# Last attention layer: shift and maximum in one VectorE pass per head, subtraction on GpSimd, one exponent per group

**Trace summary.** One profiled execution on the slowest core, in us unless ns is written; L12 is line 12 of the kernel. 1 busy time (PEld: TensorE's weight loads), 2 busy tenths in 40 slices (PEclk: granted clock), 3 DMA queues, 4 the chain that ended last, 5 costly groups with the idle time before them and its releaser, 6 DMA issues. The chain is left out here.

```text
span 1062.4 us, 21806 instructions
## 1 busy us (share of the span) xinstructions
PE 956.8 (90%) x7141; PEld 794.8 (75%) x7141; DVE 668.0 (63%) x1755; ACT 563.2 (53%) x1592; POOL 419.6 (39%) x477
## 2 busy tenths in 40 slices
PE   6968898799999999997999999999788788888789
PEld 5734556599998989975999999998578565665468
DVE  3277887556556665575565556557784677667492
ACT  2357775454455544532544554554341688888640
POOL 2188974502202222035022112200432897776360
PEclk9879999899999999998999999999899899999899
DMA  3420001101001110010011000000410000000001
GB/s 112 128 81 1 2 1 52 50 31 41 11 30 39 39 39 10 31 40 20 22 40 35 16 30 10 0 0 1 144 38 2 1 1 2 2 2 2 1 1 40
DMA packets 30579, 30.47 MB, mean 29 GB/s; under 512 B 2955, under 2 KB 29478, under 8 KB 30502
## 3 DMA queue, kind: packets, MB, share of 16 engines
q1 hardware_dynamic: 29158, 28.34, 8.7%
q10 hardware_dynamic: 1344, 1.15, 0.3%
HBM read 28.43 MB, written 1.05 MB: 28 GB/s over the span
## 5 line engine op out<-in xcount | busy, mean ns | idle before, releaser
L1530 ACT ACTIVATE la_probs<-bank,la_nmax 128x129 f32<-128x129 f32 x256 | 92.1, 365 | 227.0 <-DVE la_nmax L1610 227.0
L1618 DVE COPY la_probsT<-bank 128x256 f32<-128x256 f32 x128 | 53.8, 420 | 156.4 <-PE bank L1423 156.4
L1313 POOL CAST la_wo_hi<-la_wo_raw 128x512 fp32r<-128x512 f32 x16 | 11.0, 685 | 348.5 <-PE bank L89 348.3
L87 PE MATMUL bank<-la_wo_hi,la_o_lo 128*128 128x256 f32 x256 | 82.6, 323 | 1.2 <-DVE x L1641 1.2
L2276 ACT ACTIVATE at_probs<-at_masked,at_nmax 128x128 f32<-128x128 f32 x256 | 82.0, 407 | 2.7 <-DVE at_nmax L2355 2.7
L1626 DVE TENSOR_SCALAR la_probs_n<-la_probs,la_rinv 128x129 f32<-128x129 f32 x256 | 79.8, 355 | 4.5
L1436 PE MATMUL bank<-la_probsT,la_v 128*128 128x128 f32 x512 | 79.4, 278 | 2.9 <-DVE la_o_lo L1634 2.4
L1409 PE MATMUL bank<-la_kT,la_qT 128*128 128x130 f32 x512 | 78.9, 276 | 1.9 <-ACT la_qT L1514 1.0
L87 PE MATMUL bank<-la_w_hi,ctx_lo 128*128 128x256 f32 x256 | 72.4, 283 | 1.6 <-ACT la_v L1521 1.6
L863 POOL TENSOR_TENSOR a_masked<-a_masked,a_nmax 128x512 f32<-128x512 f32 x64 | 65.3, 1040 | 19.8 <-DVE a_nmax L1058 18.1
L89 PE MATMUL bank<-la_w_hi,ctx_hi 128*128 128x256 f32 x256 | 72.4, 283 | 0.0
(11 more groups left out here) (300 smaller groups left out, 2949.4 us busy)
## 6 DMA issues: line engine op xcount, KB each, us to landing
la_w_raw<-in_L_xattn_wq SPq DMA_DIRECT2D x16, 256.0 KB, 2.9
la_w_raw<-in_L_xattn_wk SPq DMA_DIRECT2D x16, 256.0 KB, 3.2
la_w_raw<-in_L_xattn_wv SPq DMA_DIRECT2D x16, 256.0 KB, 3.6
la_wo_raw<-in_L_xattn_wo SPq DMA_DIRECT2D x16, 256.0 KB, 2.7
L_xattn_w_fc<-in_L_xattn_w_fc SPq DMA_DIRECT2D x2, 1024.0 KB, 10.0
L_xattn_w<-in_L_xattn_w SPq DMA_DIRECT2D x2, 1024.0 KB, 9.5
ctx_tok<-in_ctx ACTq DMA_DIRECT2D x1, 1024.0 KB, 8.2
x<-in_x SPq DMA_DIRECT2D x1, 1024.0 KB, 8.2
```

Source lines behind the costliest of these rows:

```text
L87: pe.matmul(out, ll, rh, start=start and k == 0, stop=False)
L1530: ins = act.activation(probs[:, b % 2, h, 0:S + 1], SB[b % 2][:, h * T:h * T + S + 1], ACT.Exp, bias=nmax[:, b % 2, h:h + 1], accum_out=de ...
L1618: dve.tensor_copy(probsT[:, (b - LT) % 2, :], TB[:, 0:2 * S]).then_inc(turned_out, 1)
```

**Old kernel.**

| what | value |
|---|---|
| time, median of 3 | 1068.36 us |
| the profiled execution's own time | 1064.11 us |
| its span | 1062.4 us |
| mean granted TensorE clock | 0.965 |
| TensorE busy in the span | 956.8 us (90%) |
| VectorE | 668.0 us (63%) |
| ScalarE | 563.2 us (53%) |
| GpSimd | 419.6 us (39%) |
| last layer's exponents, first to last start | 830.4 to 994.4 us |

**Reference program.**

```python
def attention(q, k, v, mask):
    scores = jnp.einsum('bhqd,bhkd->bhqk', q, k) / jnp.sqrt(jnp.float32(HD))
    scores = scores * mask - 10000.0 * (1.0 - mask)
    probs = jax.nn.softmax(scores, axis=-1)
    return jnp.einsum('bhqk,bhkd->bhqd', probs, v)
...
ctx = merge_heads(attention(split_heads(q), split_heads(k), split_heads(v), ltor_mask))
attn_out = ctx @ w_ao + b_ao
x = hidden_states + attn_out
...
ctx = merge_heads(attention(split_heads(q), split_heads(k), split_heads(v), cross_mask))
cross_out = ctx @ w_co + b_co
x = x + cross_out
```

**Modification.** The scores of rounds 0 and 1 are issued ahead of the loop, and those of a later round at the start of step 4r + 3, one step sooner than before. VectorE no longer waits for GpSimd: it adds the shift, negates the sum, writes it back in place and takes the minimum of it, in one `tensor_tensor_reduce` per head, four per group, in place of one `tensor_reduce` over the group. The minimum of the negated scores is the negated maximum. GpSimd then writes `nmax - masked`, that is score minus maximum, in place of adding the shift. ScalarE waits for GpSimd and takes one exponent over 128x512, without a bias. VectorE's order within a round has the maximum of the first group ahead of the third mask, and that of the second ahead of the fourth.

```diff
-            def add_shift(g):
-                pool.wait_ge(masked_done, g + 1)
-                pool.tensor_tensor(masked[:, g % NM, :, :], masked[:, g % NM, :, :],
-                                   shift_of(g // 4).unsqueeze(1).to_broadcast([P, 4, S]), ALU.add)\
-                    .then_inc(shifted, 1)
+            def below_max(g):
+                pool.wait_ge(max_done, g + 1)
+                pool.tensor_tensor(masked[:, g % NM, :, :], nmax[:, g % NM, :].unsqueeze(2).to_broadcast([P, 4, S]),
+                                   masked[:, g % NM, :, :], ALU.subtract).then_inc(shifted, 1)
...
-            pool.wait_ge(shift_done, 1)
             for r in range(ROUNDS):
                 for j in range(TILES):
-                    add_shift(4 * r + j)
+                    below_max(4 * r + j)
...
             scores(0)
+            scores(1)
             for s in range(LAST_STEP + 1):
-                if s % 4 == 0 and s // 4 + 1 < ROUNDS:
-                    scores(s // 4 + 1)
+                if s % 4 == 3 and (s + 1) // 4 + 1 < ROUNDS:
+                    scores((s + 1) // 4 + 1)
...
             def exponents(g):
-                act.wait_ge(max_done, g + 1)
+                act.wait_ge(shifted, g + 1)
                 wait(act, turned, g - 3)
-                for h in range(4):
-                    ins = act.activation(probs[:, g % 4, h, :], masked[:, g % NM, h, :], ACT.Exp,
-                                         bias=nmax[:, g % NM, h:h + 1])
-                ins.then_inc(exp_done, 1)
+                act.activation(probs[:, g % 4, :, :], masked[:, g % NM, :, :], ACT.Exp).then_inc(exp_done, 1)
...
-            def maximum(g):
-                dve.wait_ge(shifted, g + 1)
-                dve.tensor_reduce(nmax[:, g % NM, :], masked[:, g % NM, :, :], X, ALU.max, negate=True)\
-                    .then_inc(max_done, 1)
+            def shift_and_max(g):
+
+                dve.wait_ge(masked_done, g + 1)
+                for h in range(4):
+                    own = masked[:, g % NM, h, :]
+                    ins = dve.tensor_tensor_reduce(own, own, shift_of(g // 4), -1.0, HUGE, ALU.add, ALU.min,
+                                                   nmax[:, g % NM, h:h + 1])
+                ins.then_inc(max_done, 1)
...
+            dve.wait_ge(shift_done, 1)
             for r in range(ROUNDS + 3):
                 g = 4 * r
                 on = r < ROUNDS
                 if on:
                     apply_mask(g)
                     apply_mask(g + 1)
+                    shift_and_max(g)
                     apply_mask(g + 2)
-                    maximum(g)
                 between(r, 0)
                 if on:
+                    shift_and_max(g + 1)
                     apply_mask(g + 3)
-                    maximum(g + 1)
                 between(r, 1)
                 if on:
-                    maximum(g + 2)
+                    shift_and_max(g + 2)
                 between(r, 2)
                 if on:
-                    maximum(g + 3)
+                    shift_and_max(g + 3)
                 between(r, 3)
```

More of the change, by code:

```diff
@@ L120 @@
 KV_HEADS, GROUP, HD0 = 8, 4, 8
+HUGE = 3.0e38
 HD3 = 16
```

**Estimate beforehand.** VectorE was taken to bound the last layer's attention: 4.9 us kept plus 5.8 us of new passes made 10.7 us a round against 10.4, 5 us lost over 16 rounds, so about 1073 us, range 1053 to 1093.

**Effect.** Change in run time: +1.9%.

The changed kernel takes 1087.7 us (median of 4 runs, 1086.86 to 1088.55) against 1068.44 us for the kernel before (median of 4): ratio 1.0191, 95% interval 1.0169 to 1.0214. It is slower by 19.3 us. The profiled execution has a span of 1085.3 us, against 1062.4.

The account below looks back on a forecast made before the run.

Parts of the forecast that it names:

- VectorE would decide the length of a round: Last layer's attention: VectorE bounds a round, from 7.6 us busy, less 2.75 for maxima, plus 5.8 for sixteen new passes.
- ScalarE would gain most: Exponents in the last layer's attention: busy time per group falls from about 1.28 us to 0.6, per round by 2.7.
- The price of a pass: VectorE's new 128x128 pass with its minimum written out: estimated 0.36 us each, 5.8 us for sixteen per round.
- the sum of a round: VectorE's work per round, 4.9 plus 5.8: 10.7 us against 10.4 before, 5 us lost over 16 rounds.
- The strongest way to the other side: VectorE's passes overlap at 0.29 us or less, rounds take 9.5 to 9.7 us, kernel near 1055; chance of faster 0.38.
- Scores a step sooner: TensorE's scores issued a step earlier in the last layer's attention: VectorE should not wait for them; no size given.

**Why the prediction of 1073 us had the direction and the range right and the size wrong.**

**Main cause.** The kernel became 19.3 us slower because VectorE's new pass, which reads two tiles of SBUF, stands still while a GpSimd instruction runs. The median pass took 284 ns, but 65 of 256 took up to 1404 ns, each ending 0.15 us after a GpSimd instruction did, 45.1 us in excess. With the pass replaced by a one-input reduction over the same 128x128 heads, GpSimd's 64 subtractions kept and the shift left out, the longest took 280 ns and the kernel 1062.43 us, ratio 0.9953 against 1.0191 for the change: the stalls cost 0.0238 of the time, about 25 us. The other 20 of the 45.1 us seem to have lain where VectorE would have waited anyway: without the stalls it waited 25.2 us for TensorE's results, with them 4.2. With the passes unchanged and GpSimd's subtraction left out, their mean fell from 458 to 349 ns and the kernel took 1059.06 us, ratio 0.9923, though part of that is the shorter wait told below. The changed kernel and the one with reductions differ in the read-out of the minimum as well, but that is nearly free: passes with it start 213 ns apart when undisturbed (874.38 to 874.59 us in VectorE's timeline, for one), and the 256 reductions without it take 53.3 us, 208 ns each.

**That VectorE would decide the length of a round** (a round is one sequence of one attention, four groups of four heads) held. VectorE was busy 51.09 of 55 us, and its waits for TensorE's results and scores and for GpSimd's shift fell from 59.5 us to 6.4.

**That ScalarE would gain most, and that this would not shorten the kernel,** held. Its exponents fell from 1.28 us of busy time to 636 ns per group (599 had been assumed), and it was busy 31.27 of 55 us instead of 48.37.

**The price of a pass, 0.36 us on average,** was near the truth by luck. VectorE's instructions for masks and passes were 140.0 us in the layer, the masks 42.2 of it, so a pass cost 97.8/256 = 0.38 us, 5.6 us more than forecast over 256 passes. The forecast took the price from rows of other operations, chiefly a multiplication over 128x129 that it read as 355 ns "alone". That row's mean hides the same stalls, as the tile view of the kernel before shows:

```profile
L1626 DVE TENSOR_SCALAR la_probs_n<-la_probs,la_rinv x256: 277/288/1267, 211.9 to 748.2; 128x129 f32<-128x129 f32 x128
```

Of these 256, 28 took 630 to 1267 ns, each ending 0.08 us after a GpSimd instruction, and the others 285 ns on average. So the row came near the price of the new pass because stalls were in both, not because the two cost the same by themselves. Undisturbed the new pass is 0.213 us from start to start, and all the rest, 0.17 us on average, is waiting for GpSimd, of which the forecast made only a mention.

**The step that failed** is the sum of a round: it held VectorE's instructions and no wait, 10.7 us against the 10.4 of before, 5 us in all. From the first to the last start of the layer's exponents it was 186.0 us against 164.0 before, so a round grew by 1.4 us and not by 0.3. The sum missed that moving GpSimd's pass from ahead of the maximum to behind it also moves what stands after it in GpSimd's order. VectorE came to wait 14.5 us, in 8 times, for a reciprocal root queued behind the round's fourth subtraction. With the root moved ahead of the third subtraction alone the kernel took 1074.5 us (ratio 1.0084), close to the 1073 that the sum had given without this wait. So the term left out measured about 11 us, and the price of the pass 5.6 us more than forecast; with the 5 us of the forecast that is some 22 us, against 19.3 measured.

**The strongest way to the other side,** passes that overlap and cost 0.29 us or less, for a kernel near 1055 us, was right on the undisturbed pass, which starts every 0.213 us, and left out what stops it. With reductions that do not stall the kernel took 1062.43 us, and with the root moved too 1052.68 us (ratio 0.9869). That is what the shorter exponents and the other order were worth once both costs were away: 1.3%, of a kernel that leaves the shift out.

**Scores a step sooner** made no measurable difference: with the old place put back alone the kernel took 1085.41 us, ratio 1.0176 (1.0148 to 1.0204) against 1.0191 (1.0169 to 1.0214). VectorE's wait for scores was 14.0 us before and 1.6 after, and it is also 1.6 us with the old place, since a late VectorE finds them ready either way. TensorE's granted clock in the middle of the layer was 1.00 before, 0.95 in the changed kernel and 0.91 with the old place, so the lower clock cost nothing that shows.

What stays open: no run kept the shift in the pass and gave it a single SBUF input, so what the change would be worth in a kernel that computes everything without the stalls isn't measured. Nor is it settled which instructions stall. Two SBUF inputs are not the only way to it: with the root moved, the normalisation, which has a single tensor as input, took up to 1128 ns beside GpSimd against 401 by itself. Reductions, and masks with one input from a bank, did not stall.

**What to carry to other kernels.**

Before work is moved to VectorE, look in a trace at how each kind of instruction fares beside GpSimd. A reduction of an SBUF tile and a mask over a bank ran beside it at full speed here. A pass with two SBUF inputs waited for it to the end, and so did a normalisation and a scaling of a single SBUF tile into another. Read minimum, median and maximum of a group, not only the mean: a median of 284 ns beside a maximum of 1404 pointed to a stall here, and the ends of GpSimd's instructions named its cause. And when a pass changes places with the step that feeds it, follow everything behind it in its engine's order: here a 0.70 us instruction in the wrong place cost 11 us.

**What the runs showed of the hardware that was not expected.**

- A VectorE pass with two SBUF inputs over 128x128 took 1.13 us in place of 0.28 beside a 1.04 us GpSimd instruction on another buffer of the same tile, and 1.40 us beside a 1.30 us one on other tiles. GpSimd gave up little: its 64 subtractions took 1038 to 1084 ns, and its bias additions over 128x512 a mean of 1327 to 1330 ns against 1276 to 1277 before.
- A VectorE normalisation (`tensor_scalar`) of one 128x256 tile of SBUF took 401 ns undisturbed and up to 1128 beside GpSimd's subtraction.
- The read-out of the minimum is an instruction of its own, 78 ns long, and almost wholly hidden: 213 ns from pass to pass with it, 208 ns from reduction to reduction without it.
- GpSimd's subtraction with one input repeated along the keys took 1040 ns over 128x512, the addition of a shift repeated over the heads 1278 ns.
